# Head values split once and stored, and attention logits from stacked float32r parts, in a four-layer graph kernel

**Trace summary.** The page is one execution under the profiler, slowest core; times in us unless marked ns, Lnnn a source line. Parts: engine busy times, 40 slices in busy tenths (PEclk is TensorE's granted clock), DMA queues, the critical chain, the costliest instruction groups (busy, mean ns, idle before and its releaser), DMA issues. The chain is left out here.

```text
span 2927.3 us, 34194 instructions
## 1 busy us (share of the span) xinstructions
PE 2523.9 (86%) x12752; PEld 1590.9 (54%) x12752; DVE 1731.6 (59%) x2274; ACT 1219.9 (42%) x1670; POOL 631.3 (22%) x392
## 2 busy tenths in 40 slices
PE   5859868888866999769998799997799998999799
PEld 2348768888843778634444534443344444444367
DVE  0760099999847334545552079999999831333235
ACT  5100186667514122212222273887888411333132
POOL 0030169999902700000000024222000000000000
PEclk6989989999999999979999889998899999999899
DMA  6100011011013602400001301003000003332212
GB/s 259 43 3 1 30 44 44 30 44 35 10 47 115 198 19 90 130 14 16 13 16 32 110 29 49 27 36 122 8 19 19 19 18 133 97 93 90 72 40 87
DMA packets 78368, 168.32 MB, mean 58 GB/s; under 512 B 10497, under 2 KB 12545, under 8 KB 73985
## 3 DMA queue, kind: packets, MB, share of 16 engines
q1 hardware_dynamic: 75920, 162.23, 16.4%
q10 hardware_dynamic: 2304, 4.20, 0.4%
HBM read 125.37 MB, written 41.03 MB: 57 GB/s over the span
## 5 line engine op out<-in xcount | busy, mean ns | idle before, releaser
L607 PE MATMUL hd_ps<-hd_V,hd_B 128*128 128x198 bf16 x4096 | 381.2, 257 | 83.2 <-POOL hd_V L643 54.5
L607 PEld LDWEIGHTS hd_ps<-hd_V,hd_B 128*128 128x128 fp8e4 x4096 | 372.9, 101 | 91.6 <-POOL hd_V L643 57.8
L621 ACT ACTIVATE hd_B<-hd_s1b,steep_s 128x2048 fp8e4<-128x2048 f32 x160 | 304.5, 1988 | 122.7 <-PE hd_ps L607 119.8
L1622 PE MATMUL n_banks<-X,AT 128*128 128x512 bf16 x1536 | 338.4, 380 | 0.0
L580 DVE TENSOR_SCALAR hd_B<-hd_s1b,minus_s 128x2048 fp8e4<-128x2048 f32 x96 | 199.2, 2141 | 139.1 <-DMA hd_s1b<-s_rows 139.1
L1639 PE MATMUL n_banks<-X,n_WT 128*128 128x512 f32 x512 | 245.7, 631 | 30.3 <-ACT n_WT L1736 30.3
L1622 PEld LDWEIGHTS n_banks<-X,AT 128*128 128x128 fp8e4 x1536 | 150.8, 98 | 183.2 <-issue 3.3
L153 PE MATMUL cs_psY<-cs_w,cs_xT 128*128 128x512 f32 x512 | 234.7, 602 | 15.4 <-ACT cs_xT L2107 11.4
L1357 PE MATMUL n_banks<-X,n_WT 128*128 128x512 f32 x512 | 229.7, 596 | 7.0 <-ACT n_WT L1396 7.0
L494 PE MATMUL lo_ps<-lo_V,AT 128*128 128x264 bf16 x1536 | 177.0, 277 | 32.2 <-DVE lo_V L486 31.3
L817 PE MATMUL l_ps<-l_X,l_slots 128*128 128x512 f32 x768 | 177.8, 394 | 6.7 <-DVE l_X L810 6.7
(11 more groups left out here) (267 smaller groups left out, 3844.1 us busy)
## 6 DMA issues: line engine op xcount, KB each, us to landing
raw<-in_adjT SPq DMA_DIRECT2D x16, 1024.0 KB, 7.7
hd_s1b<-s_rows SPq DMA_DIRECT2D x16, 1024.0 KB, 4.6
ns_raw<-in_adj SPq DMA_DIRECT2D x64, 256.0 KB, 3.1
l_rows<-x SPq DMA_DIRECT2D x32, 256.0 KB, 2.7
Xf<-n_obuf SPq DMA_DIRECT2D x32, 256.0 KB, 2.0
cs_in<-Xf SPq DMA_DIRECT2D x32, 256.0 KB, 2.8
cs_in<-Xa SPq DMA_DIRECT2D x32, 256.0 KB, 2.7
Xf_parts<-n_parts SPq DMA_DIRECT2D x16, 384.0 KB, 2.3
```

The costliest lines, as they stand in the source:

```text
L607: last = nc.tensor.matmul(ps[q][:, i // 2, (i % 2) * PARTS * BOTH:(i % 2 + 1) * PARTS * BOTH], B[h % 2][:, j, (q * QT + i) * P:(q * QT + i ...
L621: last = nc.scalar.activation(B[h % 2][:, j, :], s1b[h % 2][:], ACT.Sigmoid, bias=gat.steep_s2[:, j, h:h + 1], scale=STEEP, saturate=False)
L1622: last = nc.tensor.matmul(out, k.AT[:, j, node * P:(node + 1) * P], k.X3[:, j, n, :], start=False, stop=j == NT - 1 and n == PARTS - 1)
```

**Timings so far.**

| stretch of the span (us) | what runs | TensorE busy | VectorE busy | ScalarE busy | GpSimd busy |
|---|---|---|---|---|---|
| 160 to 355 | lower-slope sums, first matmul at 165.1 | 177.0 | 45.9 | 9.0 | 22.7 |
| 356 to 825 | heads, matmuls from 377.1 to 819 | 381.2 | 418.7 | 305.8 | 412.7 |
| 1190 to 1250 | factors of the logits, first step | 47.5 | 35.8 | 19.1 | 0 |
| 1250 to 1604 | first nucleus step, logits from 1254.3 | 320.6 | 177.8 | 83.0 | 5.7 |
| 1604 to 1665 | factors of the logits, second step | 47.2 | 0 | 19.6 | 0 |
| 1665 to 2434 | second nucleus step | 699.4 | 638.5 | 498.3 | 114.4 |

**Computes.**

```python
# layer 0: 16 heads of 32 columns, attention over the rows of adj
seq = (x @ W_seq).reshape(N, H, DH)
score1 = jnp.einsum('nhd,d->hn', seq, a1)
score2 = jnp.einsum('nhd,d->hn', seq, a2)
scores = leaky_relu(score1[:, :, None] + score2[:, None, :], negative_slope=0.2)
scores = scores + (1.0 - adj)[None, :, :] * MASK_VAL
hidden = jnp.einsum('hij,jhd->ihd', softmax(scores, axis=-1), seq).reshape(N, D_IN)
hidden = elu(hidden @ W_out + b_out)
...
# layer 2: two steps; top-p nucleus of a softmax over all nodes
logits = (Xa @ W1) @ W2 @ (Xa @ W3).T      # 64 columns between
order = jnp.argsort(-logits, axis=1)
...                                        # keep the largest until 0.9 of the mass
A = softmax(masked, axis=1)
Xf = R @ Xf
Xa = A @ Xa
Z = Z + (Xf @ U1s[s] + Xa @ U2s[s])
```

**Patch.** Three things change together.

- The lower-slope phase weighs and splits the values of both slopes for all heads: 32 units (16 tiles, two sets of weights), with VectorE weighing and subtracting and ScalarE casting, and no GpSimd. The parts lie head by head in one tile V, and are stored to DRAM (16 stores, 12.98 MB in all) after the last unit; the lower-slope matmuls read their halves of 8 heads out of V in pieces of 33 elements. The sums C take the place of seq, so that they are copied after all units are split.
- The heads phase loads each head's parts (three buffers) in place of making them; GpSimd only combines. VectorE makes 5 rows of tiles of B in place of 6, ScalarE 11 in place of 10.
- Keys are split into two float32r parts, kH and kL, each held twice over on 128 rows; queries are stored as their high part on 64 rows over their low part on the other 64. Two float32r matmuls over 128 rows replace one float32 matmul over 64. The splits run on VectorE in the factors' phase; the three bf16 parts of X for the hops, made there before by VectorE from a second load, are made by GpSimd during the first nucleus step.

The second nucleus step also lets two of its work tiles share memory.

```diff
+def lower_slope_sums(nc, k, gat, values):
...
+    RING = 3
+    UNITS = 2 * NT
     room = Room(nc, gat.start)
...
-    V3 = [room.take("lo_V3_0", [P, NT, 2, HC], BF16)]
-    room = Room(nc, k.top)
-    V3 += [room.take(f"lo_V3_{n}", [P, NT, 2, HC], BF16) for n in range(1, PARTS)]
-    whole = [room.take(f"lo_whole{u}", [P, HEADS, DC], F32) for u in range(SLOTS)]
-    rest = room.take("lo_rest", [P, HEADS * DC], F32)
+    V = room.take("lo_V", [P, HEADS, NT, PARTS, 2 * DC], BF16)
+    whole = [room.take(f"lo_whole{u}", [P, HEADS, DC], F32) for u in range(RING)]
...
+        def part(n, a):
+            kind = 1 - n // NT
+            return V[:, :, n % NT, a, kind * DC:(kind + 1) * DC]
...
+        @block.sync
+        def _(sp):
+            sp.wait_ge(split, UNITS)
+            for h in range(HEADS):
+                sp.dma_start(values[h], V[:, h, :, :, :]).then_inc(stored, 16)
+            sp.wait_ge(stored, 16 * HEADS)
...
+            def weigh(n):
+                weight = (gat.vl if n < NT else gat.v)[:, n % NT, :].unsqueeze(2)
+                if n >= RING:
+                    dve.wait_ge(split, n - RING + 1)
+                nc.vector.tensor_tensor(whole[n % RING][:], gat.seq[:, n % NT, :, :],
+                                        weight.broadcast_to([P, HEADS, DC]), ALU.mult).then_inc(weighed, 1)
+
+            def subtract_first(n):
+                dve.wait_ge(part_cast, first_cast(n))
+                nc.vector.tensor_tensor(whole[n % RING][:], whole[n % RING][:], part(n, 0),
+                                        ALU.subtract).then_inc(rest_ready, 1)
+
+            def subtract_second(n):
+                dve.wait_ge(part_cast, second_cast(n))
+                nc.vector.tensor_tensor(part(n, 2), whole[n % RING][:], part(n, 1), ALU.subtract).then_inc(split, 1)
+
+            for n in range(UNITS + 2):
+                if n < UNITS:
+                    weigh(n)
+                if 1 <= n <= UNITS:
+                    subtract_first(n - 1)
+                if n >= 2:
+                    subtract_second(n - 2)
+
+        @block.scalar
+        def _(act):
+            def cast_first(n):
+                act.wait_ge(weighed, n + 1)
+                nc.scalar.copy(part(n, 0), whole[n % RING][:]).then_inc(part_cast, 1)
+
+            def cast_second(n):
+                act.wait_ge(rest_ready, n + 1)
+                nc.scalar.copy(part(n, 1), whole[n % RING][:]).then_inc(part_cast, 1)
+
+            for n in range(UNITS):
+                cast_first(n)
+                if n:
+                    cast_second(n - 1)
+            cast_second(UNITS - 1)
+            for i in range(NT):
+                act.wait_ge(summed, i + 1)
+                nc.scalar.copy(k.C[:, i, :, :].rearrange("p (c h) d -> p c (h d)", c=2),
+                               ps[i % AT_ONCE][:, :, 0:HC]).then_inc(kept, 1)
...
-                        last = nc.tensor.matmul(out[:, c, 0:HC], k.AT[:, j, i * P:(i + 1) * P], V3[p][:, j, c, :],
+                        last = nc.tensor.matmul(out[:, c, 0:HC], k.AT[:, j, i * P:(i + 1) * P],
+                                                V[:, c * HALF:(c + 1) * HALF, j, p, DC:2 * DC],
...
-    OWN = 6
+    OWN = 5
     CUTS = (OWN, 11, NT)
...
+            def load_values(h):
+                if h >= VBUFS:
+                    sp.wait_ge(summed, (h - VBUFS + 1) * NQ)
+                sp.dma_start(V[h % VBUFS][:], values[h].rearrange("p j a n -> p j (a n)")).then_inc(V_in[h % VBUFS], 16)
+
             for h in range(HEADS):
                 if h >= 2:
                     sp.wait_ge(by_vector, h - 1)
                     sp.wait_ge(compared, (h - 1) * (len(CUTS) - 1))
                 sp.dma_start(s1b[h % 2][:], s1_rows[h, :].partition_broadcast(P)).then_inc(s1_in[h % 2], 16)
+                if h == 1:
+                    for g in range(VBUFS - 1):
+                        load_values(g)
+                if h >= 1 and h + VBUFS - 2 < HEADS:
+                    load_values(h + VBUFS - 2)
 
...
-                pe.wait_ge(v_split, h + 1)
+                pe.wait_ge(V_in[h % VBUFS], 16 * (h // VBUFS + 1))
...
-            def split_v(h, v):
-
-                ch = Chain(pool, pool_steps)
-                rows = gat.seq[:, :, h * DH:(h + 1) * DH]
-                for n, weights in enumerate((gat.v, gat.vl)):
-                    weight = weights[:, :, h:h + 1]
-                    ch.link(nc.gpsimd.tensor_tensor(whole[:, :, n * DC:n * DC + DH], rows,
-                                                    weight.broadcast_to([P, NT, DH]), ALU.mult))
-                    ch.link(nc.gpsimd.tensor_copy(whole[:, :, n * DC + DH:(n + 1) * DC], weight))
-                if h >= 2:
-                    pool.wait_ge(summed, (h - 1) * NQ)
-                parts = [V3[v][:, :, a * BOTH:(a + 1) * BOTH] for a in range(PARTS)]
-                ch.link(nc.gpsimd.tensor_copy(parts[0], whole[:]))
-                ch.link(nc.gpsimd.tensor_tensor(whole[:], whole[:], parts[0], ALU.subtract))
-                ch.link(nc.gpsimd.tensor_copy(parts[1], whole[:]))
-                nc.gpsimd.tensor_tensor(parts[2], whole[:], parts[1], ALU.subtract).then_inc(v_split, 1)
...
+                    for f in range(FT):
+                        nc.tensor.matmul(psK[u][:, 0:P], w3[:, f, :, :].rearrange("p n a -> p (n a)"), xT[u][:, f, :],
+                                         start=f == 0, stop=f == FT - 1)
+                    for f in range(FT):
+                        last = nc.tensor.matmul(psQ[u][0:DA, 0:P], w1[:, f, :], xT[u][:, f, :],
+                                                start=f == 0, stop=f == FT - 1)
...
+                    at = DS(t * P, P)
+                    dve.wait_ge(kq_summed, done(t))
+                    ch.link(copied_by_vector(nc, kH[:, at], psK[u][:, 0:P]))
+                    nc.vector.tensor_tensor(kL[:, at], psK[u][:, 0:P], kH[:, at].bitcast(F32),
+                                            ALU.subtract).then_inc(k_split, 1)
+                for u in range(SLOTS):
+                    t = g * SLOTS + u
+                    at = DS(t * P, P)
+                    dve.wait_ge(q2_summed, done(t))
+                    ch.link(copied_by_vector(nc, q2[:, at], psR[u][:, 0:P]))
+                    nc.vector.tensor_tensor(q2[DA:P, at], psR[u][DA:P, 0:P], q2[DA:P, at].bitcast(F32),
+                                            ALU.subtract).then_inc(q2_ready, 1)
...
                 for c in range(NQ):
-                    last = nc.tensor.matmul(psL[:, c * 512:(c + 1) * 512], qT[t % SLOTS][:],
-                                            kT[:, c * 512:(c + 1) * 512], start=True, stop=True)
+                    cols = slice(c * 512, (c + 1) * 512)
+                    nc.tensor.matmul(psL[:, cols], qT[t % SLOTS][:], kH[:, cols], start=True, stop=False)
+                    last = nc.tensor.matmul(psL[:, cols], qT[t % SLOTS][:], kL[:, cols], start=False, stop=True)
...
                 nc.gpsimd.partition_all_reduce(nu.bad_all[:, t:t + 1], nu.bad[:, t:t + 1], P, RMAX).then_inc(bad_all_ready, 1)
+                rows, parts = k.X[:, t, :], k.X3[:, t, :, :]
+                ch.link(nc.gpsimd.tensor_copy(parts[:, 0, :], rows))
+                ch.link(nc.gpsimd.tensor_tensor(part_rest[:], rows, parts[:, 0, :], ALU.subtract))
+                ch.link(nc.gpsimd.tensor_copy(parts[:, 1, :], part_rest[:]))
+                ch.link(nc.gpsimd.tensor_tensor(parts[:, 2, :], part_rest[:], parts[:, 1, :], ALU.subtract))
```

More of the change, by code:

```diff
@@ L275, in __init__ @@
         self.steep_s2 = room.take("steep_s2", [P, NT, HEADS], F32)
+        assert room.at <= k.parts_at
+        room = Room(nc, k.parts_at)
+        self.seq = room.take("seq", [P, NT, HEADS, DC], F32)
+        k.keep_attention(k.parts_at)
+        assert k.top == room.at
         self.start = room.at
-        k.keep_attention(self.start + NT * N)
 def attention_scores(nc, k, gat, x, W_seq, a1, a2, s1_rows):
@@ L410, in _ @@
                     dve.wait_ge(seq_summed, done(t))
-                    copied_by_vector(nc, gat.seq[:, t, :], psY[u][:]).then_inc(seq_kept, 1)
+                    rows = gat.seq[:, DS(t, 1), :, 0:DH].rearrange("p a h d -> p (a h) d")
+                    copied_by_vector(nc, rows, psY[u][:].rearrange("p (h d) -> p h d", d=DH)).then_inc(seq_kept, 1)
                     dve.wait_ge(seq_kept, done(t))
-                    rows = gat.seq[:, t, :].rearrange("p (h d) -> p h d", d=DH)
                     for n, a in enumerate((a1r, a2r)):
@@ L473, in _, with first_cast, second_cast @@
+        def first_cast(n):
+            return 1 + n + max(n - 1, 0)
+        def second_cast(n):
+            return first_cast(n + 1) + 1 if n + 1 < UNITS else 2 * UNITS
+        @block.sync
[4 more added lines that the diff above has]
+            sp.wait_ge(stored, 16 * HEADS)
         @block.vector
         def _(dve):
[L475 to L487, removed]
@@ L508, in _, with attention_heads @@
                 last.then_inc(summed, 1)
```

(91 more changed lines are left out.)

61 lines of the change are left out of this document (30 added, 31 removed).

**Estimate beforehand.** Each stage was bounded differently: heads by ScalarE alternating with matmuls, lower sums by VectorE's units then matmuls, first nucleus step by TensorE, second by VectorE. -58 + 12 - 32 - 14 - 3 = -95, so 2834 us; range 2800 to 2872.

**Outcome.** Change in run time: -4.1%.

The kernel took 2811.6 us (2808.59 to 2812.99, four runs) against 2930.3 us for the kernel before on the same chip: ratio 0.9594, 95% interval 0.9577 to 0.9611, or 119 us faster. The profiled execution has a span of 2808.7 us and a granted clock of 0.941.

| stretch | before (us) | after (us) | change | forecast |
|---|---|---|---|---|
| start to first lower-slope matmul | 165.1 | 156.8 | -8.3 | none |
| lower-slope matmuls, to the last copy of sums | 189.6 | 194.5 | +4.9 | +12 |
| to the first matmul of the heads | 22.4 | 14.9 | -7.5 | none |
| heads, to the last adding up of parts | 442.0 | 378.7 | -63.3 | -58 |
| to the last matmul of layer 1 | 361.0 | 361.7 | +0.7 | none |

What follows compares the result with a forecast made beforehand.

Steps and rivals of the forecast that it cites:

- the three large terms: The three largest gains forecast: attention heads -58 us, logits in the first nucleus step -32, second nucleus step -14.
- TensorE's wait for the values: Heads: with the splits (18 us per head) taken from GpSimd, the matmuls no longer wait for the values.
- VectorE is nearly full: Heads before: six comparisons took 12.35 us with GpSimd working beside them; so one comparison moves to ScalarE.
- The term of 23.7 us per head: Heads: eleven ScalarE comparisons (21 us) plus the last mask (3 us) alternate with 22.3 us of matmuls, 3.9 less per head.
- the -58 of the forecast: Attention heads (442 us before): 3.9 us less in each of 15 periods.
- The lower-slope sums: +12 forecast: Lower-slope sums, 194 us before: about 72 us, then 132 us for twelve tiles, 204; about +12 with a slower clock.
- the 32 units: Lower-slope sums: VectorE does three passes of 0.75 us per unit, about 72 us, before ScalarE may empty the first sums.
- The way in which the kernel could have been slower: Lower-slope matmuls reading pieces of 33 elements might double their 177 us, making about 2985 us; slower overall given 0.04.
- The logits: -32 forecast in the first step: First nucleus step, bounded by TensorE: 66.1 us of float32 matmuls become 128 float32r ones, 29.6 us; about -32.
- the 14 of the forecast: Second nucleus step, bounded by VectorE: it waited 27.5 us for logits, of which -14 was credited.
- The factors of the logits: -3 forecast: Logit factors: they lose a load and ScalarE copies but store twice the query rows, -3 us.

**Why the prediction was right.**

The prediction was 2834 us, 95 us faster, in a range of 2800 to 2872; the kernel took 2811.6 us, 119 us faster. The direction, the order of the three large terms and the range held. Single terms were off both ways: the heads with their start gave 13 us more than forecast, the lower-slope sums 7 and the way to them 8, the second nucleus step 5, and the factors of the logits cost 10 where a gain was forecast.

**The main cause: the time that GpSimd needs per head beside VectorE.** Of the 119 us, 71 lie between the last lower-slope sum and the end of the 16 attention heads (464.4 us before, 393.6 after), and 70 of these in the 15 periods from one head's combining to the next, 27.3 us each before and 22.7 after. Before, GpSimd had to weigh and split a head's values in eight operations and to combine its sums in four. It went from the one to the other with 0.17 us between, and was busy for 192 of 200 us in the middle of the heads; TensorE waited 54.5 us for the values (timeline and waits before):

```profile
520.85 2.00 POOL L654 TENSOR_TENSOR hd_sums<-C,hd_sums 128x528 f32<-128x528 f32 x1 [0.17 <-POOL hd_V L643]
...
529.17 1.84 POOL L634 TENSOR_TENSOR hd_whole<-seq,v 128x512 f32<-128x512 f32 x1 [0.17 <-POOL C L657]
```

```profile
PE hd_ps L607 <- POOL hd_V L643: 54.5, 14, 7.4
```

After, GpSimd only combines and is busy for 70 of 200 us. With the eight operations put back, on tiles that nobody reads, and the values still loaded from DRAM, the heads took 430 us in place of 379, 26.1 us each: 51 of the 70 us hang on GpSimd's load alone. Another 11 came from moving one comparison in the kernel before (27.3 to 26.6 us per head); the last 8 (26.6 to 26.1) were not taken apart.

The forecast had named GpSimd's load, but as TensorE's wait for the values. That is how the load showed in the kernel before. With that wait gone and the load kept, VectorE waited for GpSimd to combine instead (37.5 us), and most of the time came back: the load sets the pace, by whichever wait. Nor is the load fixed: beside VectorE the twelve operations of a head took 26.1 us, and 14.3 in the last head, where VectorE had little to do.

**The moved comparison was worth little.** The forecast held VectorE to be nearly full and moved one of its six comparisons to ScalarE. In the kernel before, that alone gave 10 us (ratio 0.9964). Moved back in the changed kernel, it left the heads at 378.6 us in place of 378.7, a head taking 0.25 us more and the first head 4 us less. So the step "VectorE is nearly full" misread the profile: VectorE was busy for 190 of 200 us, but GpSimd, at 192, held the loop, and part of VectorE's time was the traffic of the other.

**VectorE beside GpSimd.** That the shortest comparison in the trace (1.27 us) is VectorE by itself, and the median (2.12) VectorE beside GpSimd, was right: in the first head the comparisons fell from 2.24 to 1.21 us when GpSimd had nothing to do there, and the median mask from 3.34 to 2.83. It goes both ways: GpSimd's copy of 128x16 took 0.21 us while VectorE was idle and 3.22 us beside it.

```profile
357.28 0.21 POOL L636 COPY hd_whole<-v 128x16 f32<-128x16 f32 x1
```

```profile
533.39 3.22 POOL L636 COPY hd_whole<-vl 128x16 f32<-128x16 f32 x1
```

These are rows of the timeline of the kernel before, at the start of its heads and in the middle; beside the second ran this mask:

```profile
532.91 3.62 DVE L563 TENSOR_TENSOR hd_B<-hd_B,AT 128x3072 int32<-128x3072 int32 x1
```

The Trainium skill, page "SBUF — State Buffer", section "SBUF: two separate sides", says that VectorE (in its two-port modes, or with two inputs in SBUF against a GpSimd operation that reads SBUF) and GpSimd share a pair of ports as an exclusive lock for a whole instruction, so that the later one stops and does not merely slow down; these rows agree with that, a copy of 16 elements per partition being held up until the mask of VectorE ends (536.6 us and 536.5).

**The term of 23.7 us per head was too long.** It let ScalarE's eleven comparisons and the last mask (20.9 + 2.8 us) alternate with the matmuls, one after the other. In the profile they overlap: ScalarE itself waited for TensorE, 22.3 us over 13 heads in the middle. A head takes 22.7 us; TensorE, with 256 matmuls at 87 ns and busy for 197 of 200 us, now sets the pace. Fifteen periods at 4.7 us less (27.3 to 22.7) are 70 us, where 3.9 less, 58 us, was forecast.

**The heads' start: 7.5 us sooner, and given back.** That the heads' row shows -63, near the -58 of the forecast, is in part luck of where the stretches are cut. The first matmul came 14.9 us after the last lower sum in place of 22.4, since the first comparisons no longer run beside a split, and since there is one fewer (16.9 us with it moved back). But the first head then took 39.9 us from its first matmul to its first combining in place of 33.0, where masks waited for ScalarE, one of them 6.1 us. From the last lower sum to the first combining it was 55.4 us and is 54.8.

**The lower-slope sums: +12 forecast, +4.9 measured, and 8.3 us gained ahead of them.** Counted from the phase's first operation, as the forecast did, the stretch went from 194.3 to 198.5 us, +4.2. The mechanism was right: VectorE must finish 32 units (a tile of rows with one set of weights each) before the first sums can be copied out, and TensorE waited 12.5 us there; behind the wait its granted clock was 0.64 for 4.4 us, as the forecast had allowed for. The term that was mis-sized is the 32 units: a pass of VectorE over a unit was put at 0.75 us from rows in which GpSimd was at work. Without it a pass took 0.70 us and began before the last had ended, so that a unit took 1.98 us and all of them 63 us in place of 72. The store of the parts hid behind the matmuls, as forecast: the DMA engines were busy to 0.97 from 216 to 240 us and to 0.01 from 260, and the sums went on to 351. The forecast missed that the phase used to begin with GpSimd, which started at 160.4 us, 8.5 us after ScalarE's last exponential of the phase before, where VectorE now starts at 152.8, 0.9 us after it. The way in which the kernel could have been slower, matmuls that read their values in pieces of 33 elements, did not come: 182.0 us against 177.0.

**The logits: -32 forecast in the first step, -31.8 measured.** There TensorE is the bound (busy for 261 of 267 us in the middle before), and a step that takes less of it ends that much sooner. In the middle of the step a tile got 1.88 us shorter (from the weighing ahead of its logits to the transposes behind them, 7.23 to 5.35 us), 26 us over the 14 tiles whose logits stand between other matmuls; the first two, which stand alone in a stretch with a granted clock of 0.50 before (1.2 GHz) and 0.57 after, brought the first weighing 6 us nearer (31.8 to 25.5 us after the first logits). In the middle of the step, at a granted clock of 1.00 before and 0.99 after, a float32r matmul of 512 columns took 0.23 us, four times less than the 0.9 of a float32 one (four of them from 1350.36 to 1353.99 us): the Trainium skill, page "FP8 and Floating Point Precision", section "TensorE Precision Notes", has four passes for true float32, and this trace agrees. In the second step, where VectorE is the bound, -18.7 against -14: its waits for logits fell from 27.5 us to 13.7, which is the 14 of the forecast. The other 5 us are not explained; with the same third layer the step took between 753.7 and 761.1 us in five traces. With the third layer changed alone the kernel was 38 us faster (ratio 0.9869), and its trace 43 us shorter.

**The factors of the logits: -3 forecast, +6.6 measured.** The forecast counted a load and ScalarE copies that were off the path. TensorE set the pace there (busy for 47 us of 61 before), and a pair of tiles went from 6.4 to 6.7 us with the wider matmuls (128 output rows in place of 64). In the second step, with five weight loads in place of three, the first transpose came 1.1 us later after the last store of the phase before (8.8 us against 7.7), and the split of the last queries on VectorE put the store of the queries 1.1 us later behind the last matmul (1.9 us against 0.8).

**What to carry to other kernels.**

Where two engines are both some 95% busy in a loop, ask which of them is stretched by the other: compare an operation's shortest duration with its median, and put the load of one of them back, unread, to see what it costs. A wait names the way in which a full engine holds up the loop, not its price: with the wait for the values gone and GpSimd still full, another wait took its place. Moving work off an engine that does not hold the loop gains little, however busy it looks: here the comparison gave 10 us of 442 while GpSimd held the loop, and nothing that can be told once TensorE did. A row's mean is a price under the load that it was measured in; take the shortest where that load goes away.

**What was not expected of the hardware.**

The phase of the lower sums started about 7 us later when it began on GpSimd: its first operation came at 158.4 to 160.4 us in the three traces with the old phase, and VectorE's in its place at 150.4 to 153.2 us in the four with the new one. The profile shows GpSimd idle for 12.1 us there and names nothing that it waits for. Beginning on GpSimd is not enough for it: in the heads before, GpSimd began 0.8 us after the last copy of sums ended (356.14 us). What the late start follows is GpSimd's reduction over the partitions (at 147.83 us). In the first nucleus step after, the first operation with two inputs behind each such reduction found GpSimd idle for 6.8 to 7.6 us with nothing named, 16 times of 16; but the first combining after, 258 us behind the reduction, came within 0.1 us of the sums that it waited for. What GpSimd does in that time was not tested.

Matmuls whose moving operand lies in pieces of 33 bf16 elements took no longer one by one: a median of 277 ns against 276, with ends that the profile models.
